# Zero-padded gate and bias operands, two experts ahead, and a reordered helical attention in a two-layer kernel

**Profiler page.** One profiled execution on the slowest core, in us unless ns is written; L12 is line 12 of the kernel. 1 busy time (PEld: TensorE's weight loads), 2 busy tenths in 40 slices (PEclk: granted clock), 3 DMA queues, 4 the chain that ended last, 5 costly groups with the idle time before them and its releaser, 6 DMA issues.

```text
span 99.3 us, 2159 instructions; the slowest of 8 cores (97.6 to 99.3 us)
## 1 busy us (share of the span) xinstructions
PE 89.0 (90%) x814; PEld 66.4 (67%) x814; DVE 53.0 (53%) x167; ACT 35.3 (36%) x95; POOL 17.0 (17%) x49
## 2 busy tenths in 40 slices
PE   5996779979999999998977995899998889999990
PEld 2363347459999999993523382598654449999990
DVE  0312348717743224446385667257798338876781
ACT  5017528123122221161114120167875138543320
POOL 6201283825000000002040502212100020000000
PEclk9999999999998889999999999999999999999999
DMA  2899999999999995999981000000000000000000
GB/s 36 119 274 273 358 332 322 319 339 361 357 312 386 370 245 139 272 337 357 363 324 50 3 0 0 0 3 0 7 0 7 0 0 0 10 0 0 0 0 26
DMA packets 3666, 15.63 MB, mean 157 GB/s; under 512 B 556, under 2 KB 1220, under 8 KB 3016
## 3 DMA queue, kind: packets, MB, share of 16 engines
q1 hardware_dynamic: 3656, 15.50, 48.8%
HBM read 15.43 MB, written 0.07 MB: 156 GB/s over the span
## 4 chain that ended last, share of the span: by engine, by line
PE 64%; DVE 11%; DMA 9%; ACT 5%; POOL 4%; issue 3%; SPq 2%; DVEq 0%; POOLq 0%
PE low L272 34%; PE high L272 23%; DMA rwk<-in_rwk 9%; PE high L280 2%; SPq L233 2%; DVE yT L890 2%; PE high L285 1%; POOL rs L755 1%; DVE st L858 1%; ACT mixw L640 1%; PE low L280 1%; DVE xc L884 1%; PE high L472 1%; DVE mv L861 1%; ACT xT L620 1%
## 5 line engine op out<-in xcount | busy, mean ns | idle before, releaser
L272 PE MATMUL low<-yT,w 128*128 128x128 f32 x192 | 26.6, 285 | 0.5 <-DVE yT L890 0.5
L272 PEld LDWEIGHTS low<-yT,w 128*128 128x128 f32 x192 | 24.3, 199 | 1.4 <-DVE yT L890 1.2
L280 PE MATMUL high<-zero 128*128 128x512 bf16 x61 | 18.9, 421 | 1.0 <-POOL zero L757 1.0
L272 PE MATMUL high<-w,h 128*128 128x128 f32 x128 | 18.2, 281 | 0.0
L272 PEld LDWEIGHTS high<-w,h 128*128 128x128 f32 x128 | 16.3, 196 | 0.3
L755 POOL TENSOR_TENSOR rs<-mv,half 128x1 f32<-128x1 f32 x9 | 5.2, 582 | 47.1 <-DVE mv L861 47.1
L280 PEld LDWEIGHTS high<-zero 128*128 128x128 bf16 x61 | 6.3, 110 | 7.1 <-issue 3.4
L665 ACT ACTIVATE s<-low 128x512 f32<-128x512 f32 x8 | 4.8, 597 | 17.0 <-PE low L272 17.0
L979 DVE TENSOR_TENSOR h<-s,low 128x512 f32<-128x512 f32 x8 | 5.5, 688 | 9.7 <-PE low L272 8.4
L740 ACT ACTIVATE h<-low,att 128x128 f32<-128x128 f32 x21 | 7.1, 367 | 7.4 <-PE low L272 7.3
L620 ACT ACTIVATE xT<-high 128x128 f32<-128x128 f32 x8 | 2.2, 276 | 14.0 <-PE high L285 13.9
(11 more groups left out here) (228 smaller groups left out, 118.2 us busy)
## 6 DMA issues: line engine op xcount, KB each, us to landing
w<-in_w SPq DMA_DIRECT2D x8, 768.0 KB, 17.4
w<-in_w SPq DMA_DIRECT2D x4, 1024.0 KB, 19.4
att<-in_att SPq DMA_DIRECT2D x1, 1689.5 KB, 28.1
dec<-in_dec SPq DMA_DIRECT2D x1, 653.5 KB, 9.6
zT<-in_zT SPq DMA_DIRECT2D x1, 514.0 KB, 5.3
z<-in_z SPq DMA_DIRECT2D x1, 512.0 KB, 8.2
last_row<-in_att SPq DMA_DIRECT2D x1, 512.0 KB, 27.2
norms<-in_norms SPq DMA_DIRECT2D x1, 384.0 KB, 24.7
```

Of the source, the lines that this page charges most:

```text
L272: return pe.matmul(out, lhsT, rhs, start=start, stop=stop, skip_group_check=True)
L280: pe.matmul(bank[b], zero_bf, zeros, start=True, stop=True)
```

**Starting point.**

| | before |
|---|---|
| time, median of 3 (lowest to highest) | 101.23 us (101.15 to 102.65) |
| the profiled execution's own time | 100.98 us |
| its span on the profiled core, the slowest | 99.3 us |
| spans of the 8 cores | 97.6 to 99.3 us |
| mean granted clock, by core | 0.971 to 0.985 |
| busy, TensorE | 89.0 us, 90% of the span |
| busy, VectorE | 53.0 us, 53% |
| busy, ScalarE | 35.3 us, 36% |
| busy, GpSimd | 17.0 us, 17% |
| chain that ended last | PE 64%, DVE 11%, DMA 9%, ACT 5%, POOL 4%, issue 3% |

**Computes.**

```python
# first mixture: 1 shared and 7 routed experts, 512 wide
out = silu(flat @ gate.T) * (flat @ up.T) @ down.T          # weighted by the router's top 2
# helical attention: 16 heads of 8, 64 helical features, in 32 pairs
q_hel = einsum('bshd,hed->bshe', qh, Whel) + bhel            # k_hel likewise
qn, kn = scramble(l2norm(pairs of q_hel)), scramble(l2norm(pairs of k_hel))
attn = softmax(0.5 * (qh . kh / sqrt(hd)) + 0.5 * (qn . kn) / 32)
out = (attn @ vh) @ Wo.T + bo
# second mixture: 16 experts, 256 wide, top 3
hidden = relu(x @ W1[e] + b1[e])
out = sum_e gate_topk[e] * (hidden @ W2[e] + b2[e])
```

**Modification.**

- Second mixture: `AHEAD` is 2 and not 3. `gate1`, `gateT` and `mb2` are 128x128 and not 16 wide; GpSimd fills `gate1` and `mb2` with zeros at the program's start, and the transposition of the gates, its copy and the bias product go over the full 128.
- Helical attention: the fourth strip comes behind the first group's `hel` products on all three engines; the small products come behind the second and third groups' `hel` products; the copy of `dense` comes later on VectorE; `idle_behind_residual` and its three calls are gone.
- First mixture: the gating product of the last expert is done in two halves, and its third down product waits for the second half.

```diff
@@ -54,7 +54,7 @@
 
 
 
-AHEAD = 3
+AHEAD = 2
 SHARED_FROM = 5
 B2_AT = 9
 STRIPS = (4, 5, 6, 3)
@@ -102,7 +102,7 @@
         norms, ncol = packed("norms", NORMS)
         zT = sb("zT", [P, B, S])
         z = sb("z", [P, B, 2, D])
-        mb2 = sb("mb2", [NE1, D])
+        mb2 = sb("mb2", [P, D])
         w0 = sb("w0", [P, NE0, 3 * FF0])
         w1 = sb("w1", [P, NE1, 2 * FF1])
 
@@ -128,8 +128,8 @@
         shl, ge, gsel = sb("shl", [P, NE1]), sb("ge", [P, NE1]), sb("gsel", [P, NE1])
         euler = sb("euler", [P, NE0])
         gsum, gall = sb("gsum", [P, 1]), sb("gall", [P, 1])
-        gate0, gate1 = sb("gate0", [P, NE0 - 1]), sb("gate1", [P, NE1])
-        gateT = sb("gateT", [NE1, P])
+        gate0, gate1 = sb("gate0", [P, NE0 - 1]), sb("gate1", [P, P])
+        gateT = sb("gateT", [P, P])
 
         s0 = [sb(f"s0_{k}", [P, FF0]) for k in range(2)]
         h0 = [sb(f"h0_{k}", [P, FF0]) for k in range(2)]
@@ -183,6 +183,7 @@
         m0_gate, m0_up, m0_silu, m0_h, m0_down, m0_x = (sem("m0_" + n) for n in ("gate", "up", "silu", "h", "down", "x"))
         m1_up, m1_ra, m1_rd, m1_down, m1_x = (sem("m1_" + n) for n in ("up", "ra", "rd", "down", "x"))
         a_scores, a_probs, a_out, ban_ready = (sem("a_" + n) for n in ("scores", "probs", "out", "ban"))
+        b2_zeros, gate_zeros = sem("b2_zeros"), sem("gate_zeros")
         d1_ready, y1k_ready, eps_scaled = sem("d1_ready"), sem("y1k_ready"), sem("eps_scaled")
         affine_ready, one_ready = sem("affine_ready"), sem("one_ready")
         k_scores, k_max, k_probs, k_turned, k_copiedd, k_copieda, k_out = (
@@ -259,7 +260,8 @@
             for part, to in (("b2", b2_rows), ("bo", bo_rows)):
                 a = at_rows[part][0]
                 load(part + "_rows", to[:, :], d["rows4"][0:1, a:a + D].to_broadcast([P, D]))
-            load("mb2", mb2[:, :], d["mb2"])
+            sp_.wait_ge(b2_zeros, 1)
+            load("mb2", mb2[0:NE1, :], d["mb2"])
             for k in range(NE1 // 4):
                 sp_.dma_start(w1[:, 4 * k:4 * k + 4, :], d["w1"][k]).then_inc(w1_loaded[k], 16)
             sp_.wait_ge(m1_x, NE1 + 1)
@@ -378,6 +380,8 @@
                 else:
                     pe.wait_ge(x_kept, 2)
                 for f in range(NF0):
+                    if e == NE0 - 1 and f == NF0 // 2:
+                        pe.wait_ge(m0_h, NE0 + 1)
                     last = mm(bank[4 + e % 2][:, 0:D], chunk(h0[e % 2], f), chunk(w0[:, e, :], 2 * NF0 + f),
                               f == 0, f == NF0 - 1)
                 last.then_inc(m0_down, 1)
@@ -467,10 +471,6 @@
 
                 return mm(bank[7][:, P * b:P * b + P], spots[:, b, :], dense[:, 2, :])
 
-            def idle_behind_residual():
-
-                pe.matmul(bank[6], zero_bf, zeros, start=False, stop=False, skip_group_check=True)
-
             def rots(g):
                 pe.wait_ge(h_rot, g + 1)
                 pairs = rot[g].rearrange("p (k w b t) -> p k w b t", k=2, w=2, t=T)
@@ -487,13 +487,14 @@
                     last.then_inc(h_dot, 1)
 
             pe.wait_ge(feat_ready, 7)
-            for g in range(NG):
+            for g in range(3):
                 strips(g)
             pe.wait_ge(h_split, 1)
             for k in range(2):
                 for c in range(2):
                     last = hel(0, k, c)
             last.then_inc(h_hel, 1)
+            strips(3)
 
             pe.wait_ge(h_split, 3)
             half = [slice(0, 64), slice(64, P)]
@@ -501,9 +502,6 @@
                 hel(1, 0, c, half[0])
                 last = hel(2, 1, c, half[1])
             last.then_inc(h_half, 1)
-            for w in range(2):
-                mm(chunk(bank[7], w), compact[:, w, :], yT[7][:, :])
-            mm(chunk(bank[7], 2), yT[7][:, :], proj[:, 2 * NG * P:PROJ]).then_inc(h_small, 1)
             pe.wait_ge(h_half, 1)
             for c in range(2):
                 last = hel(1, 1, c, half[1])
@@ -511,6 +509,9 @@
                     last.then_inc(h_hel, 1)
                 last = hel(2, 0, c, half[0])
             last.then_inc(h_hel, 1)
+            for w in range(2):
+                mm(chunk(bank[7], w), compact[:, w, :], yT[7][:, :])
+            mm(chunk(bank[7], 2), yT[7][:, :], proj[:, 2 * NG * P:PROJ]).then_inc(h_small, 1)
             pe.wait_ge(h_split, 4)
             for k in range(2):
                 for c in range(2):
@@ -530,13 +531,10 @@
             place_values(2)
             pe.wait_ge(h_dot, 2)
             rots(1)
-            idle_behind_residual()
             dots(1)
             place_values(3).then_inc(h_v, 1)
-            idle_behind_residual()
             pe.wait_ge(h_dot, 3)
             rots(2)
-            idle_behind_residual()
             rots(3)
 
             idle(3, 3)
@@ -603,7 +601,7 @@
                 if e == 3:
 
                     pe.wait_ge(m_gates, 2)
-                    pe.transpose(bank[7][0:NE1, P:2 * P], gate1[:, :], ident).then_inc(m_gT, 1)
+                    pe.transpose(bank[7][:, P:2 * P], gate1[:, :], ident).then_inc(m_gT, 1)
                 if e == 8:
                     pe.wait_ge(m_gTs, 1)
                     pe.wait_ge(loaded["mb2"], 16)
@@ -703,9 +701,10 @@
                 act.wait_ge(h_ln, g + 1)
                 act.activation(n, n, ACT.Exp, scale=-0.5).then_inc(h_inv, 1)
 
-            for g in range(NG):
+            for g in range(3):
                 even(g)
             squares(0)
+            even(3)
             inverse(0)
             squares(1)
             squares(2)
@@ -745,7 +744,7 @@
                     act.activation(ge[:, :], shl[:, :], ACT.Exp).then_inc(m_exp, 1)
                 if e == 9:
                     act.wait_ge(m_gT, 1)
-                    act.activation(gateT[:, :], bank[7][0:NE1, P:2 * P], ACT.Copy).then_inc(m_gTs, 1)
+                    act.activation(gateT[:, :], bank[7][:, P:2 * P], ACT.Copy).then_inc(m_gTs, 1)
 
         @block.gpsimd
         def _(pool):
@@ -768,6 +767,8 @@
             for r in (mxr, numr, denr):
                 pool.memset(r[:, 0:1], 0.0)
             pool.memset(npast[:, :].rearrange("p (b t) -> p b t", t=T)[:, :, 0:1], -NEG).then_inc(r_first, 1)
+            pool.memset(mb2[:, :], 0.0).then_inc(b2_zeros, 1)
+            pool.memset(gate1[:, :], 0.0).then_inc(gate_zeros, 1)
 
             inverse_std(0)
             pool.wait_ge(loaded["rows4"], 16)
@@ -976,7 +977,9 @@
                 dve.wait_ge(m0_up, e + 1)
                 if e >= 2:
                     dve.wait_ge(m0_down, e - 1)
-                dve.tensor_tensor(h0[e % 2][:, :], s0[e % 2][:, :], bank[2 + e % 2], ALU.mult).then_inc(m0_h, 1)
+                parts = (slice(0, FF0),) if e < NE0 - 1 else (slice(0, FF0 // 2), slice(FF0 // 2, FF0))
+                for part in parts:
+                    dve.tensor_tensor(h0[e % 2][:, part], s0[e % 2][:, part], bank[2 + e % 2][:, part], ALU.mult).then_inc(m0_h, 1)
 
             def add_expert(e):
                 dve.wait_ge(m0_down, e + 1)
@@ -1060,13 +1063,14 @@
                                                     ALU.min, ALU.mult)
                 last.then_inc(h_rot, 1)
 
-            for g in range(NG):
+            for g in range(3):
                 odd_rows(g)
             squared_lengths(0)
+            odd_rows(3)
+            unit_pairs(0)
+            squared_lengths(1)
             dve.wait_ge(h_small, 1)
             dve.tensor_copy(dense[:, :, :].rearrange("p w t -> p (w t)"), bank[7][:, 0:3 * P]).then_inc(h_dense, 1)
-            unit_pairs(0)
-            squared_lengths(1)
             squared_lengths(2)
             unit_pairs(1)
             squared_lengths(3)
@@ -1111,7 +1115,8 @@
                 dve.scalar_tensor_tensor(X, bank[4 + e % 3][:, 0:D], gate1[:, e:e + 1], X, ALU.mult, ALU.add).then_inc(m1_x, 1)
 
             choose(1, NE1, TOP1)
-            gates(1, NE1, gate1[:, :])
+            dve.wait_ge(gate_zeros, 1)
+            gates(1, NE1, gate1[:, 0:NE1])
             for e in range(NE1):
                 if SHARED_FROM <= e + AHEAD < NE1:
                     rectify(e + AHEAD)
```

**Forecast.** TensorE was taken to bound the kernel where the change acts, with VectorE taking over at the helical attention's last scores. Gains of 0.38 + 0.2 + 0.3 + 0.07, about 0.95 us, gave 100.3 us, between 99.4 and 101.2 us.

**After the run.** The kernel now needs 1.2% less time.

| | before | after |
|---|---|---|
| time, median of 8 runs each (lowest to highest) | 101.31 us (100.89 to 102.65) | 100.28 us (100.03 to 100.76) |
| ratio | | 0.988, 95% interval 0.984 to 0.992 |
| the profiled execution's own time | 100.98 us | 100.26 us |
| span of its slowest core | 99.3 us (core 6) | 98.5 us (core 1) |
| spans of cores 0 to 3, then 4 to 7 | 98.8 to 99.1, 97.6 to 99.3 us | 97.2 to 98.5, 96.4 to 97.3 us |

The kernel is 1.2% faster, 1.03 us by the medians.

The account below looks back on a forecast made before the run.

Parts of the forecast that it names:

- The bias product's odd shape costs 0.38 us: Second mixture: the bias product contracts 16 rows between products over 128; a full 128 returns 0.38 us, all on the path.
- With two experts ahead, the first down product fills half of TensorE's early wait for the banks, 0.2 us: Second mixture, start: the first down product fills the wait for banks ScalarE empties; half of 0.42 us counted, 0.2 us.
- The helical attention gains 0.3 us: Helical attention, last scores: without fillers and with the first group's chain one strip earlier, the maximum comes 0.3 us sooner.
- I expect them ready: Helical attention: small products, dense copy and GpSimd's masks end about 1.3 us later, eating their slack, but still in time.
- The two halves of the last gating product gain 0.05 to 0.1 us: First mixture: two of four down products start before the last gating product ends; 0.05 to 0.1 us stays.

**Why the prediction held in its total, and which steps missed.**

The forecast was 100.3 us, about 0.95 us less than before, and the kernel takes 100.28 us, 1.03 us less by the medians (ratio 0.988, interval 0.984 to 0.992). A stage below runs from the start of one layer's normed features, on VectorE, to the next layer's, and the last one to the last weighted sum. The main cause of the gain is the second mixture, where TensorE is the limit on every core: that stage fell from 16.57 to 15.95 us, 0.62 us, on all eight. Two edits make it: the transposed gates and the bias product over a full 128 (0.39 us with them alone) and the first products running two experts ahead instead of three (0.24 us alone). The helical attention adds 0.16 to 0.66 us depending on the core, and its size was forecast wrong.

- **The bias product's odd shape costs 0.38 us.** Held. With the shapes alone changed the stage took 16.18 us (0.39 less), with `AHEAD = 3` kept, and the six TensorE records with the bias product fell from 1.05 to 0.67 us; with `AHEAD = 2` alone they stayed at 1.05 us. The Trainium skill, TensorEngine Tiling (Array Packing), Key Properties, says that a change of the tiling mode, not only of the tile, drains TensorE. The product over 16 rows between products over 128 fits it: the gap went with the shape, and it lay in the two starts behind each change of shape, 0.20 to 0.21 us apart instead of 0.11.
- **With two experts ahead, the first down product fills half of TensorE's early wait for the banks, 0.2 us.** Held: 0.24 us with `AHEAD = 2` alone. Half was a guess that came out near, and the early records still lose 0.18 us of the 0.42 (1.07 us for eight records, against 0.89 at 0.111 us each).
- **The helical attention gains 0.3 us.** This term was mis-sized, and its make-up was wrong: it was made a sum of a filler's share and a share of the order. The helical stage at full clock, by the order and by the three unread products among the last scores (the fillers), took 17.49 us (old order, fillers), 17.24 us (old order, none), 17.58 us (new order, fillers) and 16.83 us (new order, none). TensorE's score products and VectorE's unit pairs limit the last scores in turn. The order brings the pairs 0.62 us forward, and that is worth nothing (0.09 us are lost) until the fillers go; the fillers alone are worth 0.25 us. Both together give 0.66 us. This holds at full clock: with a granted clock of 0.81 and without fillers the stage took 18.23 to 18.25 us in the old order and 18.22 or 18.23 us in the new one.
- **"I expect them ready", of the masks behind the later small products.** Held, with nothing to spare. Before, the masks ended 6.57 us after the features and the products that need them started at 7.70; now they end at 7.93 and the products start at 7.98, 0.22 us behind the start of the record ahead of them, against 0.21 us before. So the slack of 1.13 us is used up and some 0.02 us is lost. What the later small products did cost, the prediction looked for in the wrong place, as the next point shows.
- **What no step of the prediction had: TensorE runs out of loaded instructions.** The copy of the dense queries, keys and values now ends 6.70 us after the features instead of 5.46, and TensorE's sequencer waits for it. The transfer of a 16 KB piece of the program starts at 7.9 us instead of 6.6, 1.0 to 1.4 us behind the copy on every core of the changed kernel. Without fillers TensorE needs the first instruction of that piece some 2.3 us after the transfer starts, while the transfer takes 0.90 to 1.43 us and TensorE resumes some 1.45 us behind its end: it stands idle there for up to 0.51 us. That it is the program it waits for was shown by 24 waits early in the program on a semaphore that had long been set, which moved the stop by exactly their 12 instructions. That the request stood behind the wait was shown by 48 of them, on the four cores at full clock: the transfer started at 5.25 to 5.88 us, ahead of the copy's end, and the stage took 16.83 or 16.84 us. On the four cores at 0.81 the same program's transfer still started 1.1 to 1.2 us behind the copy, at 8.30 to 8.43 us, so its place ahead of the wait is not the whole condition, and the rest stays open. The slowest core of the profiled run is the one with the longest stop, 17.33 us. The Trainium skill, Runtime: NRT & Kernel Launch, Instruction fetch mechanics, has the sequencer refill its instruction memory in 16 KiB blocks of 256 instructions through its own DMA queue, and calls the cost of a block's border "mostly hidden". The size of the transfers agrees, 16,384 bytes. The cost was hidden before the change and cost the stage nothing on cores 0, 4, 5 and 7 after it, but it took 0.15 to 0.50 us of the stage on the other four, and the measurement decides.
- **The two halves of the last gating product gain 0.05 to 0.1 us.** Mis-sized: at full clock it is 0.21 us (2.89 to 2.68 us from the last silu to the last weighted sum, on cores 4 to 7). I priced the earlier end of one instruction against the cost of two; but the first half ends before TensorE is done with the expert ahead, the second before TensorE needs it, and the whole gap between the two experts goes (2.16 to 1.95 us). On cores 0 to 3 it does not show (3.06 us before, 3.06 to 3.20 us after): their stretch at a granted clock of 0.81 ended at 44.1 to 44.8 us after and 42.8 to 43.4 us before, and covered more of that expert.

That the total came out within 0.1 us is in part luck, because the errors cancel: where nothing interferes the parts are worth 0.62 + 0.66 + 0.21 = 1.49 us, half as much again as forecast, but the metric is the slowest core. Core 1, the slowest of the profiled run after, got 0.62 + 0.16 us of it and nothing of the gating term. What other executions' slowest cores got was not taken apart; the start-up alone differs by up to 1.4 us between cores (the second stage's features start at 11.03 to 12.43 us in the profiled run after), so no single core's sum explains a median.

**What to carry to other kernels.**

Where two engines limit a stage in turn, price a change in the order and a removed filler together, by the four combinations: here the fillers are worth 0.25 us and the order -0.09 us alone, and 0.66 us together, at full clock. When small products get faster or their gaps are taken out, look for idle time marked issue in the middle of a run of like instructions at the same record on several cores; then look whether a wait stands just ahead of the place 256 instructions above it, and move that wait or the place, for instance with instructions that wait for nothing, and look at every core: here 24 places were enough at full clock and not at 0.81. A product over 16 rows between full ones cost 0.38 us more here than the same product padded with zeros to 128, and writing the zeros at the program's start took nothing off that gain (0.39 us in the stage).

**What the runs showed of the hardware that was not expected.**

- From the end of a 16 KB instruction transfer to the first instruction of TensorE that needed it: 1.45 to 1.51 us on four cores of one kernel, 1.38 to 1.50 us on five of another, and 1.27 to 1.38 us on three more cores of the first that stopped for under 0.2 us. The transfers took 0.90 to 1.43 us there, and this spread, with the start's (7.73 to 8.07 us after the features), goes with how long a core stops.
- Without the unread products between the scores, in the old order, one of the four cores that had had the full clock until then dropped to a granted clock of 0.50 for 3.41 us at 71.76 us and lost 0.7 us; TensorE had been busy 1.38 of 1.70 us ahead of it. In that stage it was seen on no core of the changed kernel, and one core does not show that the missing fillers caused it.
- The kernel before took 101.31, 99.04 and 107.08 us on three chips, with mean granted clocks of 0.97 to 0.99 on the first and cores at 0.86 to 1.00 on the third. The changed kernel was 1.2% faster on the first, and its variants with early waits 1.3% and 1.6% on the others, the last without an interval.
